# Mixer of an adaLN-mLSTM layer: token norm, zero weight and skip bias leave POOL, and the denominator enters the head norm under its root

## The chip, the cores and the metric

The kernel runs as one program on one core of a Trainium2 chip. It drives five instruction streams: PE (TensorE, matmuls), DVE (VectorE), ACT (ScalarE), POOL (GpSimd) and SP (SyncE, which only issues DMAs here). The metric is the device time of one execution in microseconds, smaller is better. The kernel before took 1393.86 us, the median of three executions (1393.83, 1393.86 and 1397.29). The profiler recorded a separate execution.

## The reference, cut to what matters

One layer works on 4096 tokens of width 256: an mLSTM token mixer whose input and output are modulated by a condition (six rows `mod[0..5]` for each batch half), then a mixture of experts. The change touches only the mixer and the token that it hands to the experts.

```
xn   = layernorm(x) * ln_g + ln_b           # of the modulated, normed token
r_t  = xn @ W_up_r.T + b_up_r               # gate branch, 512 wide
x_c  = silu(conv(xn @ W_up_l.T + b_up_l))
x_skip = x_c @ W_skip.T + b_skip            # 512 wide
num, den  = mLSTM over 256 tokens, 8 heads of 64;  den = max(n.q, 1)
h    = sigmoid(x_t @ W_o.T + b_o) * (num / den)
hn   = layernorm(h, per head) * mh_g + mh_b # eps 1e-6
out  = (hn + x_skip) * silu(r_t)
mixer result = out @ W_down.T + b_down + x
token for the experts = layernorm(result) * mod[4] + mod[3]
layer output = result + mod[5] * (experts + zero_weight * token)
```

The zero weight is the sum of the routing weights that fell to eight experts that return the token itself.

## The kernel before, in words

The tokens are cut into 8 groups of 512, each of 4 tiles of 128 tokens (tokens on the 128 partitions). A group has a **front** (layer norm, input transposes, projections of the whole group) and four **steps** s = 0 to 3, one for each tile. The mixer is a software pipeline written out by hand. One body works on the four steps of group g and on the front of group g+1. The first body is followed by three passes of a loop of two bodies (six loop bodies), then by a last body without a front and a rest that drains the pipeline. At each step four tiles are in work, one behind the other:

- lag 0: scores, decay and weighting of the tile (`weigh` on DVE), and the token-major projections r, o, v and skip (`by_token` on PE; each is one PSUM bank, 128x512);
- lag 1: `mix` (PE multiplies the weighted scores and the state; DVE sums numerator and denominator and centres each head), then the head norm: ACT squares, DVE sums the squares to `hvar`, ACT takes Ln and Exp for `hrstd`, DVE multiplies (`head_out`), and `gate_out` makes (hn * mh_g + skip) * silu(r), on POOL in every body but the rest;
- lag 2: the output is transposed on PE, multiplied by `w_down`, `mixer_out` on DVE adds the residual and takes the statistics, `out_norm` makes the normed token;
- lag 3: the token is transposed, its logits computed, and `route` on DVE chooses experts and weights; POOL adds the zero experts' share.

In step s = 2 (LN_STEP) the front's layer norm runs too: `layer_norm_h` on DVE makes the modulated token `z` for the four tiles, POOL's `residual` turns `z` into the residual in three operations of 128x1024, and `layer_norm_out` on DVE writes the second norm. In s = 0 POOL splits the front's activations into a high and a low 16-bit half; in s = 1 DVE computes the gates' running sums.

Every engine goes through its list in program order. Order between engines, and between two dependent instructions of one engine, is by counting semaphores. `link` on DVE makes the next instruction wait until the one given has finished. `settle` on POOL is a 128x1 dummy between two dependent operations (L1351 in the profile). The eight PSUM banks go to the jobs in the order of PE's list, so PE can run at most eight jobs ahead of the engines that empty the banks.

All biases of r and o enter through a matmul with a matrix of ones over 64 rows (L828): row 0 of the bias tile holds the high half, row 32 the low half, the others are zero. Skip's bias is added on POOL (L1432) after ACT has copied the bank. The lines that matter in the profile:

- DVE: `weigh` L1622 to L1627, `mix` L1634 to L1653 (maximum L1647, reciprocal L1648, numerator times reciprocal L1649, times sigmoid L1650, head sums L1651), `head_norm` L1657, `out_norm` L1694, `head_out` L1661, `route` L1706 to L1724, `layer_norm_h` L1542 to L1546, its statistics L1549, `layer_norm_out` L1560, the gates' sums L1587 to L1606.
- POOL: residual L1358, L1361, L1363; token times `mod[4]` L1406, plus `mod[3]` L1409; `gate_out` L1415, L1418, L1420; zero share times `mod[5]` L1427, plus the mixer's result L1429; skip plus bias L1432.
- PE: bias L828, projections L517, score L853, mix L874, L882, L890, output transposes L898, token transposes L911.

## Time and profile before

The profiled execution took 1395.16 us, of which 1392.1 us are the span from its first to its last instruction; 3.06 us lie around it. That is 1.30 us over the median of 1393.86 us.

| stretch of the span | us | what runs |
| --- | --- | --- |
| 0 to 108.39 | 108.39 | conditions, weights, first front |
| 108.39 to 201.81 | 93.42 | first body |
| 201.81 to 889.64 | 687.83 | six loop bodies |
| 889.64 to 954.76 | 65.12 | last body |
| 954.76 to 1016.00 | 61.24 | rest of the mixer |
| 1016.00 to 1392.10 | 376.10 | experts |

| engine | busy us over the whole span | share |
| --- | --- | --- |
| PE | 1187.7 | 85% |
| DVE | 1046.8 | 75% |
| POOL | 650.3 | 47% |
| ACT | 598.4 | 43% |

Busy time is that of the engine's recorded instructions; an instruction that is held back by another engine after it has started counts as busy, so the same instruction can show a longer duration in one place than in another. In the windows below, the first is all six loop bodies, the other two are the steps s = 2 and s = 3 of one group as PE goes through them. PEclk is the clock that TensorE was granted, as a share of its full 2.4 GHz; 0.50 is the lower level, 1.2 GHz.

### The profile page before, as it was taken

What the parts mean: (1) busy time and instruction counts of PE and PEld (TensorE: products, weight loads), DVE (VectorE), ACT (ScalarE), POOL (GpSimd) and SP (SyncE); (2) the same over time, 40 slices, a digit from 0 to 9 for tenths busy, and PEclk for the clock granted to TensorE, in tenths of its full rate; (3) what the DMA queues carried; (4) which work ended last, traced back from release to release, by engine and by line L of the source; (5) the groups of instructions that cost most, each with busy time, mean ns of one, the idle gap of its engine ahead of it and who ended that gap; (6) DMA issues with size and microseconds to landing.
All of it is one profiled execution on the core that took longest, in us unless ns stands there. A gap on an engine that the chain in (4) does not pass through costs nothing.

```text
span 1392.1 us, 25824 instructions
## 1 busy us (share of the span) xinstructions
PE 1187.7 (85%) x7538; PEld 727.1 (52%) x7539; DVE 1046.8 (75%) x2333; ACT 598.4 (43%) x1243; POOL 650.3 (47%) x715
## 2 busy tenths in 40 slices
PE   6569999999899979989989997997439898999991
PEld 2225556556555546655555655665415455655551
DVE  6374986986986797788598789898667766666677
ACT  2427356346534626634553572563132233333330
POOL 0524464455543555345455455353359934443403
PEclk9789999899889989989998997998559999999996
DMA  9101010010110001001010100103243312222225
GB/s 353 31 0 39 1 35 30 16 47 17 32 44 22 17 17 58 21 16 48 18 32 23 40 20 13 63 28 118 74 144 124 113 34 40 48 41 47 40 53 196
DMA packets 62514, 74.95 MB, mean 54 GB/s; under 512 B 11188, under 2 KB 54844, under 8 KB 61636
## 3 DMA queue, kind: packets, MB, share of 16 engines
q1 hardware_dynamic: 55220, 63.64, 13.9%
q0 software_dynamic: 6144, 8.92, 3.9%
q8 instruction: 54, 0.88, 0.3%
q10 hardware_dynamic: 1040, 1.05, 0.2%
q14 instruction: 56, 0.46, 0.1%
HBM read 47.37 MB, written 26.49 MB: 53 GB/s over the span
## 4 chain that ended last, share of the span: by engine, by line
PE 40%; DVE 27%; issue 17%; POOL 8%; ACT 3%; DMA 2%; DVEq 1%; SPq 1%; POOLq 0%; ACTq 0%
PE bank L517 12%; PE bank L1013 7%; PE bank L1023 4%; PE bank L890 4%; PE bank L874 3%; PE bank L1047 2%; DVE arena L1560 2%; PE bank L853 2%; DVE arena L1649 1%; DVE arena L1650 1%; PE bank L882 1%; DVE arena L1651 1%; POOL arena L1468 1%; POOL arena L1373 1%; PE bank L748 1%
## 5 line engine op out<-in xcount | busy, mean ns | idle before, releaser
L517 PE MATMUL bank<-arena 128*128 128x512 f16 (+3 forms) x2592 | 537.0, 365 | 21.6 <-DVE arena L1850 14.7
L517 PEld LDWEIGHTS bank<-arena 128*128 128x128 f16 (+1 forms) x2592 | 243.2, 103 | 279.2 <-issue 42.8
L1013 PE MATMUL bank<-arena 128*128 x720 | 175.8, 387 | 20.4 <-issue 19.7
L1351 POOL TENSOR_TENSOR arena<-arena 128x1 f32<-128x1 f32 x121 | 30.2, 249 | 307.1 <-DVE arena L1694 219.8
L1944 DVE SCALAR_TENSOR_TENSOR arena<-bank,gate_w,arena 128x256 f32 x240 | 104.6, 477 | 25.8 <-issue 24.9
L1013 PEld LDWEIGHTS bank<-arena 128*128 x720 | 68.9, 99 | 91.7 <-issue 30.3
L874 PE MATMUL bank<-arena 64*128 64x65 f32 x512 | 61.7, 309 | 40.5 <-DVE arena L1622 40.2
L1023 PE MATMUL bank<-arena 128*128 x720 | 88.6, 273 | 0.5 <-DVE arena L1984 0.5
L1176 ACT ACTIVATE arena<-arena 128x512 f32<-128x512 f32 x32 | 20.2, 632 | 151.6 <-DVE arena L1653 151.5
L890 PE MATMUL bank<-arena 128*128 128x65 f32 x512 | 83.6, 331 | 0.0
L1023 PEld LDWEIGHTS bank<-arena 128*128 128x128 f16 x720 | 70.2, 98 | 22.8 <-issue 3.1
L874 PEld LDWEIGHTS bank<-arena 64*128 64x128 f32 x512 | 56.8, 217 | 47.2 <-DVE arena L1622 43.8
L890 PEld LDWEIGHTS bank<-arena 128*128 128x128 f32 x512 | 78.6, 242 | 2.6
L1373 POOL TENSOR_TENSOR arena<-arena 128x512 f16<-128x512 f32 x32 | 34.6, 1091 | 92.1 <-ACT arena L1127 92.1
L1358 POOL TENSOR_TENSOR arena<-arena 128x1024 f32<-128x1024 f32 x9 | 21.6, 2397 | 116.7 <-DVE arena L1546 116.7
L1340 ACT CAST arena<-arena 128x512 f16<-128x512 f32 x60 | 37.1, 618 | 90.5 <-DVE arena L1979 90.5
L1168 ACT ACTIVATE arena<-bank,arena 128x128 f32<-128x128 f32 x256 | 70.2, 406 | 11.4 <-PE bank L853 7.4
L1336 ACT ACTIVATE arena<-bank 128x512 f32<-128x512 f32 x60 | 35.8, 597 | 86.8 <-PE bank L1013 86.8
L853 PE MATMUL bank<-arena 64*128 64x128 f32 x512 | 58.5, 298 | 13.3 <-ACT arena L1207 13.3
L1979 DVE TENSOR_TENSOR arena<-arena,bank 128x512 f32<-128x512 f32 x60 | 41.2, 686 | 35.8 <-PE bank L1013 32.3
L853 PEld LDWEIGHTS bank<-arena 64*128 64x128 f32 x512 | 51.9, 199 | 17.0 <-ACT arena L1207 14.3
L1622 DVE TENSOR_TENSOR arena<-bank,arena 128x512 f32<-128x512 f32 x64 | 41.4, 684 | 25.1 <-ACT arena L1168 20.7
(265 smaller groups left out, 2400.2 us busy)
## 6 DMA issues: line engine op xcount, KB each, us to landing
arena<-in_ew SPq DMA_DIRECT2D x32, 384.0 KB, 3.0
arena<-in_x SPq DMA_DIRECT2D x10, 512.0 KB, 4.5
res_dram<-arena SPq DMA_DIRECT2D x9, 512.0 KB, 3.2
arena<-res_dram SPq DMA_DIRECT2D x32, 128.0 KB, 2.1
tok_dram<-arena SPq DMA_DIRECT2D x32, 128.0 KB, 1.9
tok_rows<-arena SPq DMA_DIRECT2D x32, 128.0 KB, 1.9
x_res<-arena SPq DMA_DIRECT2D x32, 128.0 KB, 1.8
arena<-x_res SPq DMA_DIRECT2D x8, 512.0 KB, 5.5
```

What stands on the lines that cost most here:

```text
L517: mm = eng.matmul(o, xa if w_moving else wa, wa if w_moving else xa, start=start and n == 1, stop=stop and n == last)
L853: mm = pe.matmul(o[:, i * P:(i + 1) * P], head(kT[odd], h)[:, sl], head(qT[odd], h)[:, sl], start=True, stop=True)
L874: mm = pe.matmul(o[:, i * HV:(i + 1) * HV], head(qT[odd], h)[:, sl], head(state, h), start=True, stop=True)
L890: mm = pe.matmul(o[:, i * HV:(i + 1) * HV], dec_w[t % 2][par][:, i * P:(i + 1) * P], v_ext[t % 2][:, 2 * i + par, :], start=True, stop=True)
L1013: mm = pe.matmul(o, row_of(w[wi][:, :, at:at + EI]), tok_groups[:, bass.ds(g, 1), xi, k, :, :].rearrange("p g b n -> p (g b) n"), start=(n ...
L1023: mm = pe.matmul(bank[:, 4 + half, h * D:(h + 1) * D], x[r][:, b * P:(b + 1) * P], row_of(w[wi][:, :, KD * 2 * EI:EW]), start=(m == 0), st ...
L1168: ins = nc.scalar.activation(dec_w[t % 2][par][:, i * P:(i + 1) * P], src(seg, f"X{t}{p}")[:, i * P:(i + 1) * P], ACT.Exp, bias=gate_cols[ ...
L1340: nc.scalar.copy(act_hi[r], sig_g[r]).then_inc(hi_done, 1)
L1373: nc.gpsimd.tensor_tensor(xc[odd][1][:, m, :], whole[:, m % 2, :], xc[odd][0][:, m, :], ALU.subtract).then_inc(xc_lo, 1)
L1622: drained(nc.vector.tensor_tensor(w, src(seg, f"S{t}{p}"), w, ALU.mult))
L1944: ins = nc.vector.scalar_tensor_tensor(acc_b, bank[:, 4 + half, h * D:(h + 1) * D], gates[:, bass.ds(at + b * (E_R + 1), 1)], acc_b, ALU.m ...
L1979: nc.vector.tensor_tensor(sig_g[r], sig_g[r], bank[:, 2 * r + 1, :], ALU.mult).then_inc(mul_done, 1)
```

## The change

Five edits, all in the mixer and its set-up:

1. **Skip bias.** `mh_b + b_skip` is split into a high and a low half ahead of the loop, like the biases of r and o, and enters skip's bank through a bias matmul. POOL's addition is gone, and `gate_out` waits for ACT's copy of skip itself. The matrix of ones has 128 rows instead of 64, and so has every bias matmul.
2. **Token norm.** `out_norm` becomes two fused operations on DVE: (x - mean) * `mod[4]`, then * rstd + `mod[3]`. POOL's two operations and two settles are gone.
3. **Zero weight.** `route`'s last operation multiplies by the weight and by `mod[5]` at once; POOL keeps only the addition of the mixer's result.
4. **Denominator.** The reciprocal and the multiplication by it are gone: the numerator times the sigmoid is centred as it is, and `den * den * 64e-6` is added to `hvar` before the root, in place of the constant epsilon of ACT's Ln (a head norm's result does not change when its input and the root of its epsilon are scaled alike).
5. **`layer_norm_h`.** Four tensor_scalar and two 128x1024 tensor_tensor become four and four scalar_tensor_tensor of 128x256; the first four no longer wait for the rstd.

```diff
-                    pe.matmul(o, ones16[0:64, :], bias[0:64, :], start=True, stop=False)
+                    pe.matmul(o, ones16[:, :], bias, start=True, stop=False)
...
-                nc.scalar.activation(hln, hvar, ACT.Ln, bias=consts[:, 1:2], scale=1.0 / HD).then_inc(hrstd_ready, 1)
+                nc.scalar.activation(hln, hvar, ACT.Ln, scale=1.0 / HD).then_inc(hrstd_ready, 1)
...
-                    if t2:
-
-                        g, _, t, n = t2
-                        y = tok[t % 2]
-                        pool.wait_ge(tok0_ready, n + 1)
-                        settle(2)
-                        nc.gpsimd.tensor_tensor(y, y, modulation(4, g), ALU.mult).then_inc(tok_chain, 1)
-                        pool.wait_ge(tok_chain, n + 1)
-                        settle(3)
-                        nc.gpsimd.tensor_tensor(y, y, modulation(3, g), ALU.add).then_inc(tok_ready, 1)
...
-                        pool.wait_ge(skip_ready, n + 1)
+                        wait_drained(pool, b.seg, f"skip{t}", t == TPG - 1)
...
-                        settle(1)
-                        nc.gpsimd.tensor_tensor(y, y, modulation(5, g), ALU.mult).then_inc(x_fin_chain, 1)
-                        pool.wait_ge(x_fin_chain, n + 1)
...
-                    if t0:
-                        wait_drained(pool, b.seg, f"skip{s}")
-                        nc.gpsimd.tensor_tensor(skip[s % 2], skip[s % 2], skip_b, ALU.add).then_inc(skip_ready, 1)
...
-                    ins = nc.vector.tensor_scalar(z[:, t, :], x_in[:, t, :], mv1[:, t, 0:1], rstd1[:, t:t + 1],
-                                                  ALU.subtract, ALU.mult)
+                    ins = nc.vector.scalar_tensor_tensor(z[:, t, :], x_in[:, t, :], mv1[:, t, 0:1], ca, ALU.subtract, ALU.mult)
                 link(ins)
-                link(nc.vector.tensor_tensor(z, z, ca, ALU.mult))
-                nc.vector.tensor_tensor(z, z, sa, ALU.add).then_inc(h_ready, 1)
+                dve.wait_ge(ln_rstd, g * 4 + 2)
+                for t in range(TPG):
+                    ins = nc.vector.scalar_tensor_tensor(z[:, t, :], z[:, t, :], rstd1[:, t:t + 1], sa, ALU.mult, ALU.add)
+                ins.then_inc(h_ready, 1)
...
-                link(nc.vector.tensor_scalar(den, num[:, :, HD], 1.0, None, ALU.max))
-                link(nc.vector.reciprocal(rden, den))
-                link(nc.vector.tensor_tensor(by_head(hh), num[:, :, 0:HD], per_head(rden, HD), ALU.mult))
-                link(nc.vector.tensor_tensor(hh, hh, sig_o[t % 2], ALU.mult))
+                nc.vector.tensor_scalar(den, num[:, :, HD], 1.0, None, ALU.max)
+                link(nc.vector.tensor_tensor(by_head(hh), num[:, :, 0:HD], by_head(sig_o[t % 2]), ALU.mult))
+                nc.vector.scalar_tensor_tensor(den_eps, den, HD * EPS_IN, den, ALU.mult, ALU.mult)
...
-                nc.vector.tensor_reduce(hvar, by_head(outt[t % 2]), AX.X, ALU.add).then_inc(var_ready, 1)
+                link(nc.vector.tensor_reduce(hvar, by_head(outt[t % 2]), AX.X, ALU.add))
+                nc.vector.tensor_tensor(hvar, hvar, den_eps, ALU.add).then_inc(var_ready, 1)
...
+                y = tok[t % 2]
+                dve.wait_ge(var3_ready, n + 1)
+                dve.wait_ge(row_stored[t % 2], g * 32 + t // 2 * 16)
+                link(nc.vector.scalar_tensor_tensor(y, xo[t % 2], mv3[:, 0:1], modulation(4, g), ALU.subtract, ALU.mult))
                 dve.wait_ge(rstd3_ready, 2 * n + 2)
-                dve.wait_ge(row_stored[t % 2], g * 32 + t // 2 * 16)
-                nc.vector.tensor_scalar(tok[t % 2], xo[t % 2], mv3[:, 0:1], rstd3, ALU.subtract, ALU.mult).then_inc(tok0_ready, 1)
+                nc.vector.scalar_tensor_tensor(y, y, rstd3, modulation(3, g), ALU.mult, ALU.add).then_inc(tok_ready, 1)
...
-                nc.vector.tensor_scalar(tok0[t % 2], tok[t % 2], zero_w, None, ALU.mult).then_inc(zero_ready, 1)
+                nc.vector.scalar_tensor_tensor(tok0[t % 2], tok[t % 2], zero_w, modulation(5, g), ALU.mult, ALU.mult).then_inc(zero_ready, 1)
...
-            for n, row in (("b_r", bias_r), ("b_o", bias_o)):
+            dve.wait_ge(loads["mh_b"], 16)
+            dve.wait_ge(loads["b_skip"], 16)
+            link(nc.vector.tensor_tensor(raw["b_skip"], raw["mh_b"], raw["b_skip"], ALU.add))
+            for n, row in (("b_r", bias_r), ("b_o", bias_o), ("b_skip", bias_skip)):
                 link(nc.vector.tensor_copy(raw_hi, raw[n]))
                 link(nc.vector.tensor_tensor(raw_lo, raw[n], raw_hi, ALU.subtract))
                 link(nc.vector.tensor_copy(row[0:1, :], raw_hi[0:1, :]))
                 link(nc.vector.tensor_copy(row[32:33, :], raw_lo[32:33, :]))
-            dve.wait_ge(loads["mh_b"], 16)
-            dve.wait_ge(loads["b_skip"], 16)
-            nc.vector.tensor_tensor(skip_b, skip_b, raw["b_skip"], ALU.add)
```

The line numbers move by some twenty. The first place is DVE in the end of `mix`, in every step. L1647 to L1652 of the kernel before are the maximum, the reciprocal, the two multiplications, the head sums and their scaling; the REGISTER_ALU between them belong to the links.

```order
L1647 TENSOR_SCALAR arena<-arena 128x8
L1518 REGISTER_ALU
L1648 RECIPROCAL arena<-arena 128x8
L1518 REGISTER_ALU
L1649 TENSOR_TENSOR arena<-arena 128x512
L1518 REGISTER_ALU
L1650 TENSOR_TENSOR arena<-arena 128x512
L1518 REGISTER_ALU
L1651 TENSOR_REDUCE arena<-arena 128x8
```

The same place in the changed kernel; L1629 is the small fused operation that makes the scaled square of the denominator.

```order
L1627 TENSOR_SCALAR arena<-arena 128x8
L1628 TENSOR_TENSOR arena<-arena 128x512
L1498 REGISTER_ALU
L1629 SCALAR_TENSOR_TENSOR arena<-arena 128x8
L1630 TENSOR_REDUCE arena<-arena 128x8
```

Between the maximum and the head sums one of two 128x512 operations and the reciprocal are gone, and a 128x8 operation has come in. The second place is DVE a little later in the step: the sum of squares, `out_norm` and `head_out`, before:

```order
L1657 TENSOR_REDUCE arena<-arena 128x8
L1692 ISA
L1693 REGISTER_ALU
L1694 TENSOR_SCALAR arena<-arena 128x256
L1660 ISA
L1661 TENSOR_TENSOR arena<-arena 128x512
```

and in the changed kernel, where L1637 adds the denominator's term, and L1675 and L1677 are the two halves of the token norm:

```order
L1636 TENSOR_REDUCE arena<-arena 128x8
L1498 REGISTER_ALU
L1637 TENSOR_TENSOR arena<-arena 128x8
L1674 REGISTER_ALU
L1675 ISA
L1675 SCALAR_TENSOR_TENSOR arena<-arena,mod 128x256
L1498 REGISTER_ALU
L1676 ISA
L1677 ISA
L1677 SCALAR_TENSOR_TENSOR arena<-arena,mod 128x256
L1640 ISA
L1641 TENSOR_TENSOR arena<-arena 128x512
```

`head_out` now stands behind two operations with a second input of 128x256 where there was one operation with a single such input. The third place is POOL in the step s = 3 of the first body, before:

```order
L1351 TENSOR_TENSOR arena<-arena 128x1
L1406 TENSOR_TENSOR arena<-arena,mod 128x256
L1351 TENSOR_TENSOR arena<-arena 128x1
L1409 TENSOR_TENSOR arena<-arena,mod 128x256
L1415 TENSOR_TENSOR arena<-arena 128x512
L1418 TENSOR_TENSOR arena<-arena 128x512
L1420 TENSOR_TENSOR arena<-arena 128x512
L1351 TENSOR_TENSOR arena<-arena 128x1
L1427 TENSOR_TENSOR arena<-arena,mod 128x256
L1429 TENSOR_TENSOR arena<-arena 128x256
L1432 TENSOR_TENSOR arena<-arena 128x512
```

and in the changed kernel:

```order
L1401 TENSOR_TENSOR arena<-arena 128x512
L1404 TENSOR_TENSOR arena<-arena 128x512
L1406 TENSOR_TENSOR arena<-arena 128x512
L1412 TENSOR_TENSOR arena<-arena 128x256
```

POOL's `gate_out` is the first thing in the step, and one addition is left behind it.

## Rows read from the trace of the kernel before

**Rows 1.** Windows: us; busy PE, PEld, DVE, ACT, POOL; PEclk, DMA share, GB/s.
```profile
201.81:889.64 687.83, 633.21 (x4092) 392.96 (x4092) 552.87 (x1267) 348.52 (x748) 337.12 (x367) 0.92 0.09 29
362.93:401.47 38.54, 32.28 (x183) 20.05 (x182) 35.34 (x79) 12.77 (x30) 21.92 (x21) 0.82 0.05 15
401.47:428.08 26.61, 24.37 (x166) 14.63 (x164) 21.83 (x51) 15.60 (x36) 12.37 (x18) 0.94 0.20 62
```

**Rows 2.** Waits of PE: total us, times, longest us.
```profile
PE bank L874 <- DVE arena L1622: 40.2, 13, 6.5
```

**Rows 3.** Timeline of PE (start, length, idle before) in that group.
```profile
377.81 2.46 PE L874 MATMUL bank<-arena 64*128 64x65 f32 x14 [6.26 <-DVE arena L1622]
...
404.42 1.71 PE L853 MATMUL bank<-arena 64*128 64x128 f32 x16 [1.90 <-ACT arena L1207]
```

**Rows 4.** Windows behind the first of these two idle times.
```profile
377.80:384.50 6.70, 6.69 (x45) 6.45 (x46) 6.22 (x19) 0.51 (x2) 4.00 (x6) 0.50 0.01 2
384.50:391.00 6.50, 6.50 (x35) 3.96 (x35) 5.04 (x12) 0.63 (x1) 0.00 (x0) 0.65 0.01 1
```

**Rows 5.** Single lines of DVE: shortest/median/longest ns, first and last start.
```profile
L1627 DVE TENSOR_TENSOR arena<-arena x32: 701/1707/1727, 113.4 to 956.6; 128x520 f32<-128x520 f32 x32
L1718 DVE CAST picked<-arena x32: 180/1180/1295, 203.5 to 1010.9; 128x32 f32 x24, 128x32 f16<-128x32 f32 x8
L1591 DVE TENSOR_TENSOR_SCAN arena<-arena x8: 1273/1502/2052, 88.9 to 831.5; 8x512 f32<-8x512 f32 x8
L1593 DVE COPY arena<-arena x8: 158/1042/1054, 91.4 to 834.7; 8x4 f32<-8x4 f32 x8
L1929 DVE SCALAR_TENSOR_TENSOR mod<-mod,arena x1: 485/485/485, 1031.8 to 1031.8; 128x256 f32<-128x256 f32 x1
```

**Rows 6.** Timeline of DVE, end of mix in s = 2.
```profile
386.08 0.20 DVE L1648 RECIPROCAL arena<-arena 128x8 f32<-128x8 f32 x1
...
387.05 0.69 DVE L1650 TENSOR_TENSOR arena<-arena 128x512 f32<-128x512 f32 x1
```

**Rows 7.** Timeline of DVE, layer norm and token norm in s = 2.
```profile
389.31 1.38 DVE L1542 TENSOR_SCALAR arena<-arena 128x256 f32<-128x256 f32 x4
...
393.64 1.41 DVE L1549 BATCH_NORM_STATS2 arena<-arena 128x6 f32<-128x256 f32 x4
...
397.74 1.23 DVE L1694 TENSOR_SCALAR arena<-arena 128x256 f32<-128x256 f32 x1
398.88 0.68 DVE L1661 TENSOR_TENSOR arena<-arena 128x512 f32<-128x512 f32 x1
399.48 4.36 DVE L1560 TENSOR_SCALAR arena<-arena 128x256 f32<-128x256 f32 x4
```

**Rows 8.** Timeline of POOL in the same stretch, residual and gate_out.
```profile
396.46 2.35 POOL L1361 TENSOR_TENSOR arena<-arena,mod 128x1024 f32<-128x1024 f32 x1
398.89 2.88 POOL L1363 TENSOR_TENSOR arena<-arena 128x1024 f32<-128x1024 f32 x1
...
405.04 1.27 POOL L1418 TENSOR_TENSOR arena<-arena 128x512 f32<-128x512 f32 x1
```

**Rows 9.** Timeline of PE around one bias matmul.
```profile
340.67 1.24 PE L517 MATMUL bank<-arena 128*128 128x512 f16 x5
341.84 0.39 PE L828 MATMUL bank<-arena,ones 64*128 64x512 f16 x1
342.16 1.04 PE L517 MATMUL bank<-arena 128*128 128x512 f16 x4
```

**Rows 10.** Timeline of DVE ahead of the loop: bias split, then skip's bias.
```profile
75.61 0.43 DVE L1830 CAST arena<-arena 128x512 f16<-128x512 f32 x1
...
77.43 0.69 DVE L1836 TENSOR_TENSOR arena<-arena 128x512 f32<-128x512 f32 x1
```

**Rows 11.** Timeline of PE in the rest.
```profile
975.94 1.09 PE L898 MATMUL bank<-ident,arena 128*128 128x128 f32 x4 [7.45 <-POOL arena L1420]
995.61 1.08 PE L898 MATMUL bank<-ident,arena 128*128 128x128 f32 x4 [7.90 <-DVE arena L1672]
```

33 lines of the change are left out of this document (15 added, 18 removed).

## The prediction, made before the changed kernel ran

> **What bounds the kernel now.** I read the windows by stage first, then the idle times of PE, and then went along the instructions that end them. In the windows the six loop bodies are 687.83 us, 114.64 each, half of the span; PE is busy 633.21 of them at a mean clock of 0.92, DVE 552.87, POOL 337.12 [rows 1]. So PE is the bound where it runs, but two of a group's four steps hold idle time and a reduced clock: s = 2 lasts 38.54 us with PE busy 32.28 at clock 0.82, s = 3 lasts 26.61 with PE busy 24.37 at 0.94 [rows 1]. The list of waits names the larger one: PE's mix (L874) waits for DVE's weigh (L1622), 40.2 us in 13 waits [rows 2]. The timeline of PE shows it in this group as 6.26 us at 377.81, and the second one as 1.90 us at 404.42, where the score matmul waits for ACT's softmax of the routing, which DVE's L1706 starts [rows 3]. Behind the first wait the clock is 0.50 for 6.70 us and 0.65 for 6.50 us [rows 4]: 0.50 x 6.70 + 0.35 x 6.50 = 5.6 us of PE's work lost. Behind the second it is (1 - 0.94) x 26.61 = 1.6 us.
>
> So a group's period follows this path: DVE through the tail of s = 0 and all of s = 1 until weigh; PE through mix; DVE through s = 2 until routing; PE through s = 3, s = 0 and part of s = 1 until DVE depends on it again. What the change takes from POOL counts only where POOL held DVE on this path. It does hold it: L1627 has a median of 1.71 us and a shortest case of 0.70, the routing's cast L1718 1.18 and 0.18, the scan L1591 1.50 and 1.27, the copy L1593 1.04 and 0.16 [rows 5]. L1694 at 397.74 starts while POOL's L1361 runs, and ends at 398.97, just after that one's end at 398.81 [rows 7, 8]: a DVE instruction of such a kind waits for the running POOL operation.
>
> **The change part by part**, in a loop body, DVE up to weigh:
> - Skip bias off POOL: L1627 falls from 1.71 to 0.70. I count half, -0.55, as the output's low half behind it is released by ACT. Upper bound -1.0, lower 0.
> - Mix: from L1648's start to L1650's is 386.08 to 387.05, 0.97 us, and goes; the new 128x8 operation between multiplication and head sums is put at the 0.20 of L1648 [rows 6]. -0.8.
> - Norm until head_out: the small addition 0.20 (the same row), two fused operations at 0.48 (L1929 [rows 5]) in place of one; a plain L1694 beside no POOL work is bounded by L1542's 1.38 for four, 0.35 [rows 7]. That is 0.20 + 0.96 - 0.35 = +0.8; the first fused operation fills the wait for ACT's root, so +0.5 (0.2 to 0.8).
> - Routing: L1718 and operations like it wait for one POOL operation each. POOL loses two 128x256 operations and two settles ahead of gate_out there, but gate_out's three of about 1.27 us [rows 8] stay. One blocked operation fewer, 1.18 - 0.18 = 1.0, of which I take -0.75 (-1.0 to 0).
> - Gates' sums: POOL's L1427 and L1432 go, L1429 stays. L1591 and L1593 fall to their shortest, (1.50 - 1.27) + (1.04 - 0.16) = -1.1 (0 to -1.6 with a second scan).
> - The zero weight's fused operation, 0.48 for 0.35: +0.13.
>
> Sum until weigh: -0.55 - 0.8 + 0.5 - 0.75 - 1.1 + 0.13 = -2.6. PE's wait of 6.26 becomes about 3.7. The mix behind it runs under a low clock, and ends the sooner the shorter the wait; I take -0.6 of the 5.6 us as gain (0 to -3).
>
> In s = 2: mix -0.8. layer_norm_h takes 389.31 to 393.64, 4.33 us [rows 7]; eight fused operations at a spacing of 0.41 (between L1542's 0.35 and L1929's 0.48) and a link are 3.4, so -0.9 (-1.7 to -0.3). The Trainium skill (VectorE: DVE Perf Modes, The perf-mode tier table) puts a 32-bit tensor_scalar at twice the speed of a tensor_tensor, 1227 against 2293 ns for 2048 elements; if a fused operation with a second tensor goes by the slower line, each of the eight takes 0.13 us more than a tensor_scalar, 0.48 in all, and this edit gives -0.5 instead; L1929's 0.485 agrees with that, and which of the two holds when they follow one another no row shows.
>
> Then comes the part that costs. POOL's residual starts when z is ready, and its three operations follow one another closely: L1361 ends at 398.81, L1363 starts at 398.89 [rows 8]. Before, L1694 and L1661 both slipped through between them, and head_out ended at 399.56, 5.9 us after z. Now the first fused operation slips through, the second waits for the first to finish, finds L1363 running and waits for its end (401.77, 8.1 us after z), and head_out ends about 0.7 later, 8.8 after z: +2.9 (bounds: 0 if both slip through, +2.9 as nothing of the residual is left behind L1363). Behind it stands layer_norm_out, 4.36 us, most of it until now the wait for L1363; it now meets gate_out, which starts with head_out's end, three operations of 1.27 with one DVE operation between each: I leave it at 4.36 (1.6 without any wait, 5.5 if it waits for all three). ACT's softmax and PE's score follow the routing behind it.
>
> Release of s = 3: -2.6 - 0.6 - 0.8 - 0.9 + 2.9 = -2.0.
>
> PE: five L517 of 0.39 end-to-end take 1.24, a spacing of 0.21; from the last of them (341.52) over L828 to the next L517 at 342.16 is 0.64, where two spacings would be 0.42 [rows 9]. So a bias over 64 rows costs some 0.2 us more than a full one, presumably because its weights are not loaded ahead. Eight of them in a group give -1.6 (0 to -1.6), four new ones for skip cost 4 x 0.21 = +0.85: -0.7, of which I take -0.5, since only the stretches in which PE is the bound count.
>
> A group: -2.5; six loop bodies: -15. First body, with two of its four steps like these: -1.5. Ahead of the loop one more bias is split, 75.61 to 77.43 = 1.8 us, on DVE in the stretch for which PE waits [rows 10], and layer_norm_h gives back 0.8: +1. Last body: three steps in which DVE is the bound, each -0.8 (mix) + 0.5 - 0.75 - 0.55 and more POOL time gone, about -1.5: -4.5. Rest: PE's idle times are 7.45 us behind POOL's gate_out and 7.90 behind DVE's [rows 11]; gate_out no longer stands behind the token's two operations (-1.0 against the norm's +0.5), mix -0.8 in each, and behind the last tile POOL's part of the token and of the zero share goes, put at 1 us each like gate_out's advance: -5 (-2 to -6). The experts are not touched.
>
> Sum: -15 - 1.5 + 1 - 4.5 - 5 = -25. From the profiled 1395.16 that is 1370; the profiled execution was 1.30 over the median, so 1369 for a median. I say 1370.
>
> **Rivals.**
> A. As above, 1370 (1355 to 1383).
> B. The loop gains nothing: the release of s = 3 comes out even (0 for the routing, the gates' sums and L1627, as gate_out moves into the room that the other POOL work leaves). Then only ends and set-up count, -10: 1384. For it: POOL still carries gate_out beside the same DVE work. Against it: mix's 0.97 us is plainly on the path.
> C. Slower. At the start of s = 3 the wait of 1.90 grows, since PE comes earlier and layer_norm_out waits for all of gate_out (5.5 for 4.36, release at -0.8). With some 3 us less until weigh the wait is above 4 us, and then the clock falls as it did behind 6.26 us, 5.6 lost instead of 1.6. A group: -0.8 - 0.5 + 4.0 = +2.7, six of them +16, and first body the same +2.7, set-up +1, ends -9.5: 1405. It decides from about 4 us at L853. The Trainium skill (SBUF — State Buffer, Who interferes with whom) says that a DVE instruction with two SBUF inputs and a GpSimd instruction that reads SBUF exclude each other, and that the one behind is fully blocked; that speaks against every fused operation beside the residual, and L1694's end behind L1361 agrees.
> D. Larger: the wait at L874 shrinks so far that the clock stays up there. Then the 5.6 us come back for the most part: -6.5 a group, -39, with the others -10: 1346. For it: 1.71 and 1.18 us cases are many. Against it: 3.7 us are still left by my sum.
>
> **How the numbers follow.** A 0.52, B 0.18, C 0.13, D 0.13, anything else 0.04. The range takes in B, and D's place, and stops short of C: 1346 to 1392. A difference of 0.3% (4.2 us) is what a measurement can tell from none. Faster by more: A, D and most of B, 0.81. Within: rest of B and some between B and C, 0.08. Slower: most of C, 0.11.
>
> **What would show it.** In the changed profile: bias matmuls with a spacing of 0.21; L1627's successor near 0.70; mix 0.8 shorter; PE's wait before L874 at 3 to 4 us; in s = 2 the second fused operation ending with the residual's last, and the routing's start some 2 us earlier against weigh's former place; PE's wait before L853 at 2 to 4 us with a clock in s = 3 above 0.90. POOL's busy time in the loop should fall clearly below its 337.12 us [rows 1]. I am wrong if s = 3 runs at a clock near 0.82, or if DVE takes longer from squares to head_out than I take it in every step.

## The result: 1344.79 us, a ratio of 0.964, twice the forecast gain

The changed kernel takes 1344.79 us, the median of four executions from 1337.98 to 1348.38; the kernel before takes 1394.05 beside it. The ratio is 0.9636 with a 95% interval of 0.9594 to 0.9678. The forecast was 1370 with a range of 1346 to 1392, so the kernel is 25 us faster than forecast and just outside the range.

The profiled execution of the changed kernel took 1348.38 us, with a span of 1346.6. Against the 1395.16 of before that is -46.8 us, which the windows distribute like this:

| stretch | before | after | difference | forecast |
| --- | --- | --- | --- | --- |
| ahead of the loop | 108.39 | 108.86 | +0.5 | +1 |
| first body | 93.42 | 88.31 | -5.1 | -1.5 |
| six loop bodies | 687.83 | 657.97 | -29.9 | -15 |
| last body, to the output transpose that waits | 65.12 | 60.25 | -4.9 | -4.5 |
| rest of the mixer, to the first index matmul | 59.98 | 55.02 | -5.0 | -5 |
| index and experts | 377.36 | 376.19 | -1.2 | 0 |
| around the span | 3.06 | 1.78 | -1.3 | 0 |

Two rows carry nearly all of the miss: the loop bodies and the first body. First the rows of the changed kernel that answer to [rows 1]: the six loop bodies, then s = 2 and s = 3 of one group; the columns are the same.

```profile
197.17:855.14 657.97, 618.81 (x4116) 391.61 (x4117) 502.31 (x1307) 345.95 (x748) 223.60 (x199) 0.93 0.10 31
...
352.82:386.64 33.82, 30.11 (x184) 18.99 (x183) 31.93 (x81) 11.92 (x27) 15.92 (x16) 0.90 0.05 17
386.64:415.78 29.14, 25.10 (x166) 16.22 (x165) 21.59 (x58) 15.50 (x36) 7.93 (x7) 0.88 0.18 57
```

POOL's busy time in the loop fell from 337.12 to 223.60 us and DVE's from 552.87 to 502.31. In the group shown s = 2 is 4.7 us shorter and s = 3 2.5 us longer. The list of waits answers to [rows 2], PE's timeline to [rows 3]:

```profile
PE bank L870 <- DVE arena L1602: 23.7, 8, 3.7
```

```profile
364.73 1.89 PE L870 MATMUL bank<-arena 64*128 64x65 f32 x16 [3.71 <-DVE arena L1602]
...
391.43 3.10 PE L849 MATMUL bank<-arena 64*128 64x128 f32 x16 [3.74 <-ACT arena L1203]
```

The wait before mix is 3.71 us where 3.7 was forecast, and there are 8 such waits where there were 13. The wait before the score is 3.74 us here and 2.5 in the mean of the six groups (2.2 before). The windows behind the two waits, which answer to [rows 4]:

```profile
364.70:371.40 6.70, 6.67 (x50) 6.36 (x51) 6.30 (x20) 0.51 (x2) 4.02 (x6) 0.60 0.01 4
371.40:377.90 6.50, 6.50 (x39) 3.58 (x38) 6.10 (x16) 0.63 (x1) 0.03 (x1) 0.88 0.00 0
391.43:398.03 6.60, 6.60 (x28) 4.22 (x29) 4.60 (x18) 6.09 (x14) 0.72 (x1) 0.59 0.19 59
```

Behind the first wait the clock is 0.60 and 0.88, where it was 0.50 and 0.65: 3.5 us of PE's work lost instead of 5.6. Part of that gain is lost again behind the second wait, at 0.59. This group is not the mean: over the six groups, the lower clock (a step's length times one less its granted clock) cost 4.8 us in s = 2 where it had cost 6.0, and 2.6 us in s = 3 where it had cost 2.0.

The single lines of DVE that answer to [rows 5]: all 32 instances of the first are now at 0.70 us, and the copy at 0.16 is no longer held. The cast is still held in most places, as gate_out stayed on POOL.

```profile
L1607 DVE TENSOR_TENSOR arena<-arena x32: 701/701/703, 113.7 to 918.2; 128x520 f32<-128x520 f32 x32
L1701 DVE CAST picked<-arena x32: 180/1176/1187, 198.3 to 967.7; 128x32 f32 x24, 128x32 f16<-128x32 f32 x8
L1571 DVE TENSOR_TENSOR_SCAN arena<-arena x8: 1273/1273/2048, 89.4 to 798.4; 8x512 f32<-8x512 f32 x8
L1573 DVE COPY arena<-arena x8: 157/157/158, 91.8 to 800.8; 8x4 f32<-8x4 f32 x8
```

DVE and POOL in s = 2, answering to [rows 7, 8]; L1525 is the second half of the layer norm, L1529 the statistics that begin when z is ready, L1677 the second half of the token norm, L1641 head_out, L1540 layer_norm_out:

```profile
374.22 1.67 DVE L1521 SCALAR_TENSOR_TENSOR arena<-arena,mod 128x256 f32<-128x256 f32 x4
376.11 1.68 DVE L1525 SCALAR_TENSOR_TENSOR arena<-arena,mod 128x256 f32<-128x256 f32 x4 [0.23 <-DVE arena L1521]
377.82 1.41 DVE L1529 BATCH_NORM_STATS2 arena<-arena 128x6 f32<-128x256 f32 x4
...
383.56 2.33 DVE L1677 SCALAR_TENSOR_TENSOR arena<-arena,mod 128x256 f32<-128x256 f32 x1 [0.16 <-DVE arena L1675]
385.82 0.68 DVE L1641 TENSOR_TENSOR arena<-arena 128x512 f32<-128x512 f32 x1
386.42 4.43 DVE L1540 TENSOR_SCALAR arena<-arena 128x256 f32<-128x256 f32 x4
```

```profile
383.07 2.55 POOL L1359 TENSOR_TENSOR arena<-arena 128x1024 f32<-128x1024 f32 x1
386.58 1.37 POOL L1401 TENSOR_TENSOR arena<-arena 128x512 f32<-128x512 f32 x1 [0.96 <-DVE arena L1641]
```

The end of mix, a bias matmul with what follows it, and PE's idle times in the rest, which answer to [rows 6, 9, 11]:

```profile
371.80 0.17 DVE L1627 TENSOR_SCALAR arena<-arena 128x8 f32<-128x8 f32 x1
371.88 0.69 DVE L1628 TENSOR_TENSOR arena<-arena 128x512 f32<-128x512 f32 x1
...
373.61 0.69 DVE L1632 TENSOR_TENSOR arena<-arena 128x512 f32<-128x512 f32 x1
```

```profile
420.59 0.38 PE L824 MATMUL bank<-arena,ones 128*128 128x512 f16 x1
420.81 1.46 PE L513 MATMUL bank<-arena 128*128 128x512 f16 x6
```

```profile
934.10 1.09 PE L894 MATMUL bank<-ident,arena 128*128 128x128 f32 x4 [5.33 <-POOL arena L1406]
952.22 1.08 PE L894 MATMUL bank<-ident,arena 128*128 128x128 f32 x4 [6.35 <-DVE arena L1652]
```

The multiplication by the sigmoid follows the maximum at once, the matmul behind a bias comes 0.22 us after it (0.32 before), and the idle times are 2.1 and 1.6 us shorter. Of the lock in s = 2: the second fused operation starts at 383.56 while the residual's last operation runs, and ends at 385.89, behind that one's end at 385.62. It takes 2.33 us in s = 2 of all six loop bodies and 0.48 in the other steps. head_out ends 8.7 us after z is ready (386.50 - 377.82).

Where the loop's 29.9 us went is seen in the steps. The table gives the length of each step of the six loop bodies, from one first matmul of a step, that with the mask (L840 before, L836 after), to the next:

| | s = 0 | s = 1 | s = 2 | s = 3 | body |
| --- | --- | --- | --- | --- | --- |
| before, mean of six | 24.37 | 25.60 | 37.58 | 27.08 | 114.64 |
| after, mean of six | 22.46 | 24.56 | 34.99 | 27.65 | 109.66 |
| difference | -1.91 | -1.04 | -2.59 | +0.57 | -4.98 |
| before, the third and fifth body | 27.85, 27.75 | | | | |
| before, the first body of the six | | 28.27 | | | |

s = 2 and s = 3 together gave 2.0 us a group, an undisturbed s = 0 gave 0.2 and an undisturbed s = 1 0.5: 2.7 us where the forecast had 2.5. That they come out so near is in part luck. In the mean of the six groups PE's wait before mix fell by 2.1 us (5.8 to 3.7) where one group gave the forecast 2.6, the clock behind it gave 1.1 for the 0.6 that was taken, and s = 3 grew by 0.57, for which the sum had nothing. The other 13.5 us of the loop come from three steps: two of the six bodies before had an s = 0 of 27.8 instead of 22.66, and one an s = 1 of 28.27 instead of 25.05. These were not in the forecast, and they are gone. The two bodies are those that start after a jump back to the loop's beginning. Rows of the kernel before that were not read for the forecast, first DVE, then PE, behind the first of the two jumps (428.08 is the start of the step):

```profile
434.20 0.69 DVE L1622 TENSOR_TENSOR arena<-bank,arena 128x512 f32<-128x512 f32 x1 [2.81 <-ACT arena L1168]
436.92 0.69 DVE L1622 TENSOR_TENSOR arena<-bank,arena 128x512 f32<-128x512 f32 x1 [2.02 <-issue]
```

```profile
437.66 1.70 PE L874 MATMUL bank<-arena 64*128 64x65 f32 x16 [1.80 <-DVE arena L1622]
439.29 0.69 PE L882 MATMUL bank<-arena 128*64 128x65 f32 x16
439.90 3.37 PE L890 MATMUL bank<-arena 128*128 128x65 f32 x16
```

Windows of the same columns as [rows 1]: first in the disturbed s = 1, then behind the wait of 1.80:

```profile
238.90:245.70 6.80, 6.80 (x36) 5.11 (x36) 6.28 (x15) 1.77 (x3) 0.00 (x0) 0.50 0.15 49
440.30:447.10 6.80, 6.80 (x24) 4.08 (x24) 5.23 (x13) 0.92 (x2) 0.00 (x0) 0.50 0.00 0
```

DVE is held 2.02 us between two instructions by nothing that the profile shows ("issue"), PE idles 1.80 us, and then L890 takes 3.37 us where it takes 2.00 in the steps that are not disturbed. The step is 5.2 us longer: 1.8 of idle time, 3.4 of a lower clock (6.8 us at 0.50). In the disturbed s = 1 PE has no wait above 0.1 us, and yet the clock is at 0.50 for 6.8 us there too, which is its 3.2 us.

### The profile page after: what moved, and what is told of

Its sections match the earlier page's. It is cut to its first block, busy times and chain, and to the rows that moved or that the text cites. A ratio compares the mean times of both kernels' runs of the same rounds, so it can differ in the third digit from the quotient of the medians.

```text
span 1346.6 us, 25684 instructions
## 1 busy us (share of the span) xinstructions
PE 1162.5 (86%) x7570; PEld 721.5 (54%) x7571; DVE 986.0 (73%) x2389; ACT 595.2 (44%) x1243; POOL 501.4 (37%) x491
## 3 DMA queue, kind: packets, MB, share of 16 engines
q10 hardware_dynamic: 1040, 1.05, 0.2%
## 4 chain that ended last, share of the span: by engine, by line
PE 52%; DVE 22%; issue 14%; POOL 4%; ACT 4%; DVEq 2%; DMA 2%; SPq 1%; POOLq 0%; ACTq 0%
PE bank L513 22%; PE bank L1009 6%; PE bank L886 4%; PE bank L849 3%; PE bank L870 3%; PE bank L1019 3%; PE bank L1043 3%; DVE arena L1540 2%; POOL arena L1448 1%; PE bank L878 1%; PE bank L824 1%; POOL consts L1440 1%; DVE arena L1969 1%; PE bank L744 1%; DVE arena L1525 1%
## 5 line engine op out<-in xcount | busy, mean ns | idle before, releaser
L513 PEld LDWEIGHTS bank<-arena 128*128 128x128 f16 (+1 forms) x2592 | 248.9, 102 | 282.3 <-issue 25.9
L1401 POOL TENSOR_TENSOR arena<-arena 128x512 f32<-128x512 f32 x31 | 40.0, 1292 | 287.9 <-DVE arena L1641 287.9
L1929 DVE SCALAR_TENSOR_TENSOR arena<-bank,gate_w,arena 128x256 f32 x240 | 104.6, 477 | 27.8 <-issue 26.4
L870 PE MATMUL bank<-arena 64*128 64x65 f32 x512 | 57.7, 298 | 23.9 <-DVE arena L1602 23.7
L886 PE MATMUL bank<-arena 128*128 128x65 f32 x512 | 77.4, 314 | 0.0
L886 PEld LDWEIGHTS bank<-arena 128*128 128x128 f32 x512 | 72.6, 226 | 2.6
L849 PE MATMUL bank<-arena 64*128 64x128 f32 x512 | 58.6, 298 | 14.9 <-ACT arena L1203 14.9
L870 PEld LDWEIGHTS bank<-arena 64*128 64x128 f32 x512 | 52.9, 206 | 30.2 <-DVE arena L1602 26.7
L1656 DVE TENSOR_TENSOR arena<-bank,arena 128x512 f16<-128x512 f32 x32 | 22.1, 689 | 58.7 <-ACT arena L1188 58.7
L849 PEld LDWEIGHTS bank<-arena 64*128 64x128 f32 x512 | 52.1, 199 | 18.6 <-ACT arena L1203 15.9
```

The costliest lines, as they stand in the source:

```text
L513: mm = eng.matmul(o, xa if w_moving else wa, wa if w_moving else xa, start=start and n == 1, stop=stop and n == last)
L849: mm = pe.matmul(o[:, i * P:(i + 1) * P], head(kT[odd], h)[:, sl], head(qT[odd], h)[:, sl], start=True, stop=True)
L870: mm = pe.matmul(o[:, i * HV:(i + 1) * HV], head(qT[odd], h)[:, sl], head(state, h), start=True, stop=True)
L886: mm = pe.matmul(o[:, i * HV:(i + 1) * HV], dec_w[t % 2][par][:, i * P:(i + 1) * P], v_ext[t % 2][:, 2 * i + par, :], start=True, stop=True)
L1401: nc.gpsimd.tensor_tensor(o, o, mh_g, ALU.mult).then_inc(out_chain, 1)
L1929: ins = nc.vector.scalar_tensor_tensor(acc_b, bank[:, 4 + half, h * D:(h + 1) * D], gates[:, bass.ds(at + b * (E_R + 1), 1)], acc_b, ALU.m ...
```

## The experiments

Fifteen kernels were run. The first four add one edit each to the kernel before, the later four take one edit each out of the changed kernel; the others are on the place of the loop's code, on the clock, and on what the s = 2 lock still costs. Ratios are against the kernel before, run on the same chip. The runs come from four chips, on which the kernel before had medians of 1393.98, 1392.45, 1394.19 and 1396.54 us; so where times from two chips are compared, what the ratios give stands beside the difference, and the two can be some 4 us apart.

### One edit alone

The denominator:

```diff
-                link(nc.vector.reciprocal(rden, den))
-                link(nc.vector.tensor_tensor(by_head(hh), num[:, :, 0:HD], per_head(rden, HD), ALU.mult))
-                link(nc.vector.tensor_tensor(hh, hh, sig_o[t % 2], ALU.mult))
+                link(nc.vector.tensor_tensor(by_head(hh), num[:, :, 0:HD], by_head(sig_o[t % 2]), ALU.mult))
+                nc.vector.scalar_tensor_tensor(den_eps, den, HD * EPS_IN, den, ALU.mult, ALU.mult)
...
+                nc.vector.tensor_tensor(hvar, hvar, den_eps, ALU.add).then_inc(var_ready, 1)
```

> The kernel before with the denominator's edit alone (no reciprocal, den squared into the head variance). Theory W (the prediction's working holds for DVE; what it missed is that PE loses a low-clock stretch behind every idle time, short ones too): mix 0.97 us shorter and the norm some 0.1 us longer, twice in a group on the path from s = 1 to s = 2, so -1.5 us a group, -12 with the ends: about 1382 us; the idle times at the loop's back edge stay (s = 0 of two loop bodies near 27.8 us), as DVE's code ahead of the loop is as long as before. Rival P (the back edge's idle time went because there is less DVE work in the step): s = 0 of all loop bodies near 22.6 us, about 1372 us.

Measured: 1382.10 us, ratio 0.9905 (0.9880 to 0.9929). s = 0 of the third and fifth loop body are 28.91 and 26.99: less work in the step did not remove the idle time at the jump. Theory W by the time and the jumps; but of the 12 us by which the profiled execution is shorter only 3.8 lie in the six loop bodies, where W had 1.5 a group, 3.0 in the first body and 4.3 behind the loop.

The layer norm (four tensor_scalar and two wide tensor_tensor become eight fused operations, as in the diff of the change):

> The kernel before with the layer norm's edit alone (eight fused operations of 128x256). Theory W: 0.7 us less in s = 2 of each group and once ahead of the loop, no more: about -6, 1388 us, if the back edge stays as it is; DVE's code ahead of the loop grows by some six instructions, and if the back edge's idle time hangs on where the loop's code begins it may go, and then 1378 us. Rival P: the back edge stays whatever the code's place, 1388 us.

Measured: 1372.21 us, 0.9845 (0.9824 to 0.9866). s = 0 is 22.66 to 22.70 in all six bodies, though this edit does nothing in s = 0. A body is 111.68 us. That is below both of theory W's figures. The larger part of its 22 us comes from the idle times at the jump; beside the run with the 14 memsets below, which removes these alone, it is 7 us (10 by the ratios), of which s = 3 of each body has 1.0 (25.65 for 26.65).

Token norm and zero weight off POOL:

> The kernel before with the token norm and the zero weight taken off POOL, nothing else. Theory W: up to weigh -1.0 (one blocked routing operation and the gates' sums), +0.5 (two fused operations) and in s = 2 +2.9 behind the residual, so a group 0 to +2; the ends gain 5: 1385 to 1400 us, and s = 3 with a longer wait before its score than before (2.2 us mean). Rival Q (POOL's relief is what the whole gain came from, the lock in s = 2 costs nothing): 1365 us or less.

Measured: 1391.36 us, 0.9974 (0.9957 to 0.9990). The idle times at the jump are gone here too (22.66 in all bodies), so alone these two edits cost about as much as that gave, 12 us beside the run with the 14 memsets (8 by the ratios): a body is 115.17 us, with s = 3 at 31.07. PE's list of waits and one of the six places show rival C of the prediction at work:

```profile
PE bank L853 <- ACT arena L1207: 30.2, 6, 5.5
```

```profile
405.28 3.10 PE L853 MATMUL bank<-arena 64*128 64x128 f32 x16 [5.50 <-ACT arena L1207]
```

The wait before the score is 5.0 us in the mean of six where it was 2.2, and the matmuls behind it run at the lower clock (3.10 us where [rows 3] have 1.71).

Skip's bias by matmul, and all bias matmuls over 128 rows:

> The kernel before with skip's bias as a matmul and all bias matmuls over 128 rows, nothing else. Theory W: PE 0.7 us a group less, L1627 and the gates' sums 1 to 1.5 less on the path, so PE's wait before mix in s = 2 falls from 5.8 to about 4.5 us; with the two short idle times of the first body gone or not: -12 to -18, 1376 to 1382 us. Rival Q' (the skip bias was hidden on POOL anyway): -4, 1390 us.

Measured: 1381.63 us, 0.9900 (0.9874 to 0.9926), in the range of theory W, but not by its mechanism: PE's wait before mix in s = 2 is 5.8 us in all six groups, where W had it fall to about 4.5. Of the loop's 12.2 us, 7.4 are in s = 0, mostly at the jumps, and 3.2 in the s = 1 that was disturbed before. The first body is 98.27 us in the profile, that of the slowest execution (1387.60), 4.9 longer than before: PE waits 2.68 us for POOL's gate_out at the start of s = 3, the clock is at 0.50 for 13.5 us behind it, and s = 3 takes 32.05 us for 24.79, while s = 2 is 2.5 shorter. Behind the second jump DVE comes later than in the other kernels (its last operation ahead of the jump starts 3.5 us into the step); PE idles only 0.32 us and another 0.09, and s = 0 is 26.57 us for 22.46:

```profile
661.57 0.43 PE L911 MATMUL bank<-ident,arena 128*128 128x128 f32 x2 [0.32 <-DVE arena L1619]
662.09 1.70 PE L874 MATMUL bank<-arena 64*128 64x65 f32 x16
663.72 0.69 PE L882 MATMUL bank<-arena 128*64 128x65 f32 x16
664.34 3.37 PE L890 MATMUL bank<-arena 128*128 128x65 f32 x16
667.50 0.63 PE L828 MATMUL bank<-arena,ones 128*128 128x512 f16 x1
```

### The place of the loop's code

The kernel before with 14 small memsets on DVE ahead of everything:

```diff
             nc.vector.memset(consts[:, 0:1], EPS_OUT)
+            for i in range(14):
+                nc.vector.memset(zap[:, i:i + 1], 0.0)
```

> The kernel before with 14 memsets of 128x1 on DVE at the program's very start, where DVE waits for data; nothing in the loop changes, but DVE's loop code begins as many instructions further on as in the changed kernel. Theory C (the idle time of PE at the loop's back edge comes from where DVE's loop code lies): s = 0 of all six loop bodies near 22.7 us instead of 27.8 in two of them, about 10 us less, 1384 us. Rival P (it went because the steps hold less work): as before, 1394 us.

Measured: 1379.06 us, 0.9914 (0.9880 to 0.9948). s = 0 is 22.65 to 22.66 in all six bodies. Not one instruction of the loop was changed, and it is 11.1 us shorter in the profiles. DVE's second L1622 behind the first jump follows the first at once (the two are merged in one row):

```profile
433.63 1.29 DVE L1622 TENSOR_TENSOR arena<-bank,arena 128x512 f32<-128x512 f32 x2 [2.84 <-ACT arena L1118]
```

So 13 us, as much as the denominator's or skip's edit gives alone, could be had without any of the five. The denominator's edit with the same memsets:

> The kernel before with the denominator's edit and the 14 memsets on DVE at the program's start. The denominator's edit alone kept DVE's loop code in its old place and kept the idle time at the back edge (s = 0 at 28.91 and 26.99 us). Theory C (place of the code): s = 0 at 22.66 in all six loop bodies, 1369 to 1373 us. Rival P (something in the loop's work): as without the memsets, 1382 us.

Measured: 1379.94 us, 0.9880 (0.9861 to 0.9899); s = 0 at 22.65 to 22.66 throughout. Place of the code again, for the steps. But the time is 7 us above theory C's, and only 2 us below the run without memsets (3.5 by the ratios): s = 3 grew from 26.56 to 27.48 and gave back about half of what s = 0 won.

The reverse, the changed kernel with DVE's loop code moved back, in two runs that leave out the biases of r, o and skip. Places are counted in DVE's list of instructions: the loop begins at 269 in the kernel before, at 283 in the changed one. In the first run it began at 270:

> The changed kernel without the split of the three row biases ahead of the loop (the biases of r, o and skip are left out), which moves DVE's loop code back to within one instruction of its place in the kernel before. Theory C: DVE is late after the loop's back edge again, PE idles in s = 0 of two loop bodies, each 3 to 5 us longer; with some 2 to 5 us saved ahead of the loop, 1345 to 1352 us. Rival P: s = 0 stays at 22.46, 1340 to 1343 us.

Measured: 1346.96 us, 0.9686 (0.9647 to 0.9724), s = 0 at 22.45 in all bodies: theory C's time, but rival P's steps. The second run moved it to 269. (Ahead of the first body the two are 5.6 and 6.5 us shorter than the changed kernel, as the split is gone, so they are compared by their steps.)

> The changed kernel without the split of the row biases (the biases of r, o and skip are left out and their tiles share one zero tile), so that DVE's loop code begins at the listed place of the kernel before, 269, where it was 270 in the run before. Theory C in its strict form (this place alone brings the idle time): s = 0 of two loop bodies at 26 us or more, 1350 us or more. Rival C' (the place matters only where DVE comes to the back edge as late as in the kernel before): s = 0 at 22.46 throughout, 1340 to 1347 us.

Measured: 1343.83 us, 0.9614 (0.9590 to 0.9638). Now the hold is back, in DVE and PE behind the first jump:

```profile
416.73 1.29 DVE L1601 TENSOR_TENSOR arena<-bank,arena 128x512 f32<-128x512 f32 x2 [5.08 <-PE bank L893]
```

```profile
417.55 0.43 PE L906 MATMUL bank<-ident,arena 128*128 128x128 f32 x2 [1.08 <-DVE arena L1601]
```

DVE idles 5.08 us behind the jump, 2 more than the 3.12 of the run before, and 5.22 behind the second. s = 0 is 27.33 behind the first jump, but 22.92 behind the second, where DVE had come so early that the hold was nearly covered (its last operation ahead of the jump started 0.8 us into the step, 2.0 at the first jump). So both halves are true: the hold hangs on the place of the code, as one instruction more or less decides, and its price on how early DVE comes to the jump. The kernel before and the one with the denominator's edit alone, both at 269, fit in: with the last operation at 3.0, 2.5 and 2.1 us PE idles 1.80, 1.25 and 0.93 us. At another place coming late costs nothing: with the 14 memsets the last operation starts at 3.0 too, and s = 0 is 22.66.

The traces show where DVE stops. They hold all of DVE's records in order, register operations included. Counted from the program's start, the loop begins at record 315 in the kernel before and with the denominator's edit alone, at 318 in this run, at 319 in the run before and at 335 in the changed kernel. In all six jumps of the first three DVE stops between records 318 and 319, for 2.4 to 2.6 us; in their first pass, into which no jump leads, the same two records are 0.5 us apart. So it is not the loop's start that is bad but a fixed boundary in DVE's list: a loop that begins up to four records ahead of it pays a second stop after the one at the jump, and in the kernels whose loop begins at or behind it there is none. The traces also hold packets of instructions (queue q14, 8 KB each); that DVE waits for one at the boundary would fit, but no row says for which engine a packet was.

The loop was not slower for the hold: s = 3 fell to 26.24 us from 27.61 in the mean, a body took 109.77 for 109.69. The kernel before had the bad place and came late (L1724 starts 3.0 us into the step); the changed kernel has another place, and its last operation starts at 1.0.

### What a short idle time costs

The changed kernel with four linked memsets of 128x512 in weigh of s = 0:

```diff
+                if t == 0:
+                    for _ in range(4):
+                        link(nc.vector.memset(hh, 0.0))
```

> The changed kernel with four linked memsets of 128x512 on DVE in weigh of s = 0, about 2.1 us, in a step in which PE does not wait now and DVE idles later on; PE should then idle some 0.8 us ahead of the mix's second part. Theory K (an idle time well below 1 us already costs PE a stretch at the lower clock): s = 0 grows by 0.8 plus 2 to 3.4 us, in all eight bodies, +22 to +34: 1367 to 1379 us. Rival N (PE loses the idle time alone): +0.8 in each, about 1351 us.

Measured: 1358.13 us, 0.9770 (0.9726 to 0.9814). Neither: in four of the six bodies PE did not wait at all (22.46), the memsets lay beside work. Behind the two jumps PE idled 1.31 and 1.17 us, and s = 0 was 27.64 and 27.55. With six memsets:

> The changed kernel with six linked memsets (3.9 us) where the run before had four, in weigh of s = 0: PE should now idle 0.5 to 1.5 us ahead of mix in s = 0 of every body, not only behind the back edge. Theory K (short idle times cost PE a stretch at the lower clock): s = 0 at 26 us or more in all loop bodies, six times +3.5 to +5, the kernel at 1366 to 1376 us. Rival N (the idle time alone): s = 0 at 23.0 to 24.0 us, at or below 1358 us.

Measured: 1363.89 us, 0.9756 (0.9736 to 0.9777). Again PE waited only behind the jumps, 2.63 and 2.71 us, with s = 0 at 30.56 and 30.62; elsewhere 22.74. The wait between is missing, so theory K was not tested where it was meant to be. The jumps of all these runs bear on it, though; where both jumps of a run are alike, one is shown:

| run | idle time of PE (us) | s = 0 | undisturbed | excess less idle time |
| --- | --- | --- | --- | --- |
| skip's bias alone | 0.32 | 26.57 | 22.46 | 3.8 |
| denominator alone | 0.93 | 26.99 | 22.66 | 3.4 |
| place 269 | 1.08 | 27.33 | 22.45 | 3.8 |
| denominator alone | 1.25 | 28.91 | 22.66 | 5.0 |
| four memsets | 1.31 | 27.64 | 22.46 | 3.9 |
| before | 1.80 | 27.85 | 22.66 | 3.4 |
| six memsets | 2.63 | 30.56 | 22.73 | 5.2 |

Ahead of mix in s = 0 the clock fell each time, and 0.32 us (with 0.09 behind it) cost as much clock as 1.80. But the idle time alone does not decide. In the same run, with skip's edit alone, the third loop body has the same two idle times ahead of the same two lines, in s = 1, and the clock stays up. First that place and the window behind it, then the window behind the jump:

```profile
464.94 0.44 PE L911 MATMUL bank<-ident,arena 128*128 128x128 f32 x2 [0.32 <-DVE arena L1619]
```

```profile
465.00:480.00 15.00, 14.91 (x116) 9.65 (x116) 12.19 (x29) 7.85 (x17) 3.07 (x6) 1.00 0.13 38
664.70:671.50 6.80, 6.80 (x25) 4.27 (x25) 6.13 (x15) 1.94 (x3) 0.00 (x0) 0.50 0.00 0
```

Waits at the start of a loop body, 0.30 to 1.05 us in these traces, never cost clock. Ahead of the score in s = 3 a wait of 1.37 us cost clock in the run with the layer norm's edit alone, and waits of 1.59 and 1.82 us, with skip's and with the denominator's edit alone, did not. And the s = 1 that was disturbed in the kernel before lost its 3.4 us behind 0.08 us. So at the jumps the loss hardly hangs on the idle time; but whether the clock falls is not told by the length of a short idle time, and what else decides it is not shown.

### One edit taken out of the changed kernel

> The changed kernel with the reciprocal and its multiplication back (all other edits kept). Alone on the kernel before, the denominator's edit gave 12 us. Theory S (the edits add up, place of code aside): 1357 us. Rival X (they work only together, as each shortens the same DVE path between weigh of s = 1 and routing of s = 2, behind which PE waits): more than alone, 1360 to 1368 us, with PE's wait before mix in s = 2 near 5 us.

Measured: 1362.61 us, 0.9754 (0.9719 to 0.9790): 17.8 us slower than the changed kernel (16 by the ratios), against 12 alone. Rival X; PE's longest wait before mix is 4.5 us.

> The changed kernel with the old layer_norm_h. Alone, beside a kernel before whose loop code was moved (1379 us), that edit gave 7 us. Theory S: 1352 us. Rival X: 1355 us or more, s = 3 longer by more than 1 us in a group.

Measured: 1353.24 us, 0.9691 (0.9655 to 0.9727): 8.5 us slower (8 by the ratios); s = 3 longer by 1.5 us. The time is nearer to theory S, the step is rival X's.

> The changed kernel with the token norm as before (one tensor_scalar on DVE, multiplication and addition on POOL). Alone, token norm and zero weight together cost 12 us against the kernel before with moved loop code, all of it in s = 3 (31.07 us for 26.66). Theory S: the token norm on DVE is a loss in any company, and without it the kernel takes 1330 to 1338 us. Rival X: it pays once skip's bias is off POOL, since gate_out is then first in the step: 1350 to 1358 us.

Measured: 1353.18 us, 0.9706 (0.9670 to 0.9743): 8.4 us slower (10 by the ratios). Rival X. The edit that, with the zero weight, cost 8 to 12 us beside a kernel before with moved code is worth 8 to 10 in company. Without it s = 3 is shorter (25.79 for 27.65 in the mean), as the lock in s = 2 is away (the token norm's one operation on DVE takes 0.40 us there), but s = 1 and s = 2 are longer by 1.2 and 1.1, the last body is 1.9 us longer to its last score, and the ends lose POOL's two operations again.

> The changed kernel with skip's bias back on POOL and the bias matmuls over 64 rows. Alone that edit gave 12 us against the kernel before, of which one back edge's idle time is 5. Theory S: 1352 to 1357 us. Rival X: 1360 us or more, with the two short idle times of the first body (s = 2 at 29.6, s = 3 at 24.8 us) back, and L1627 at 1.7 us again.

Measured: 1364.65 us, 0.9786 (0.9756 to 0.9816): 19.9 us slower (21 by the ratios), against 12 alone. That is rival X's time without its signs: s = 2 and s = 3 of the first body are 27.06 and 23.00, so of its two longer steps one is back in small part only, and L1627's counterpart stays at 0.70 us. What is longer is s = 2 and s = 3 of the loop bodies, by 0.8 and 1.5 us, with 22.3 us of waits before the score for 14.9.

The four leave-one-out differences sum to 54.5 us, a little over the whole. The four single edits sum to 48.6, but there the place of the code is counted in two of them and in part in a third; beside the kernel before with moved code (1379 us) the layer norm gives 7 to 10 and token norm with zero weight cost 8 to 12. So the edits help one another. That this is because they shorten one path with a wait of PE at each end fits the waits of these runs (28.6 us before mix without the denominator's edit, 27.1 without skip's, 23.7 with all), but was argued, not isolated.

### The lock that is left

In the changed kernel head_out of s = 2 waits for the residual. This run takes the residual's first operation off POOL: the down projection's bias enters its bank by a matmul, as skip's does.

```diff
+                pe.matmul(o[:, 0:D], ones16[:, :], bias_down, start=True, stop=False)
                 wait_drained(pe, seg, f"OT{t}")
...
-                nc.gpsimd.tensor_tensor(res, z, down_b.unsqueeze(1).broadcast_to([P, TPG, D]), ALU.add).then_inc(res_chain, 1)
-                pool.wait_ge(res_chain, g * 2 + 1)
                 settle(0)
-                nc.gpsimd.tensor_tensor(res, res, ga, ALU.mult).then_inc(res_chain, 1)
+                nc.gpsimd.tensor_tensor(res, z, ga, ALU.mult).then_inc(res_chain, 2)
```

> The changed kernel with the down projection's bias taken off POOL as well: it enters the bank by a matmul of 128x256, and the residual is two operations of 128x1024 instead of three. Theory L (the lock behind the residual sets the start of s = 3): the second fused operation of the token norm in s = 2 is released 2.4 us earlier, head_out and routing too, and PE's wait before the score in s = 3 goes from 2.5 us mean to about 0.5; with the clock behind it 2.4 to 4 us a group, -17 to -28 for seven groups, +3.5 for 32 bias matmuls, +1.5 ahead of the loop: 1322 to 1333 us. Rival M (the lock moves on to gate_out, or the PE wait is set elsewhere): within 4 us of the changed kernel.

Measured: 1324.07 us, ratio to the kernel before 0.9518 (0.9486 to 0.9550), the best of all, 20.7 us below the changed kernel (16 by the ratios). Theory L. DVE and POOL in s = 2, the same place of the same group:

```profile
378.25 2.41 POOL L1359 TENSOR_TENSOR arena<-arena 128x1024 f32<-128x1024 f32 x1
```

```profile
375.49 1.41 DVE L1529 BATCH_NORM_STATS2 arena<-arena 128x6 f32<-128x256 f32 x4
...
381.24 0.48 DVE L1677 SCALAR_TENSOR_TENSOR arena<-arena,mod 128x256 f32<-128x256 f32 x1 [0.16 <-DVE arena L1675]
381.64 0.68 DVE L1641 TENSOR_TENSOR arena<-arena 128x512 f32<-128x512 f32 x1
382.24 3.28 DVE L1540 TENSOR_SCALAR arena<-arena 128x256 f32<-128x256 f32 x4
```

The residual ends at 380.66, ahead of the second fused operation, which takes 0.48 us for 2.33; head_out ends 6.8 us after z for 8.7. The wait before the score, 14.9 us over the changed kernel's loop, is down to 0.8:

```profile
PE bank L850 <- ACT arena L1205: 0.8, 2, 0.6
```

s = 3 falls from 27.65 to 23.06 us in the mean, a body from 109.66 to 105.53.

## Why the prediction was wrong, step by step

**What held.** The terms of the sum, where one can read them in the changed trace:

| step | forecast | measured |
| --- | --- | --- |
| bias matmul to the next | 0.21 | 0.22 (L824 at 420.59, next at 420.81) |
| mix, maximum to the last multiplication | -0.8 | -1.0 (2.82 to 1.81 in s = 2) |
| squares' sum to head_out's start | +0.5 | +0.43 (1.30 to 1.73 in s = 1) |
| routing in s = 1 | -0.75 | -1.28 (5.96 to 4.68) |
| gates' sums | -1.1 | -1.07 (8.22 to 7.15) |
| PE's wait before mix | 3.7 | 3.71 |
| layer_norm_h | -0.9 | -0.73 (4.33 to 3.60) |
| z to head_out's end in s = 2 | 8.8 | 8.7 |
| layer_norm_out | 4.36 | 4.43 |
| last body, rest | -4.5, -5 | -4.9, -5.0 |

The lock in s = 2 came as described, in all six groups: L1677, which has two tensor inputs, takes 2.33 us beside the residual and 0.48 elsewhere. With the exclusion of a DVE operation with two SBUF inputs and a GpSimd operation that reads SBUF, as the Trainium skill (SBUF — State Buffer, Who interferes with whom) states it, the trace agrees by these 2.33 us; L1694, which the prediction named for it, has one tensor input.

Four fused operations in a row take 1.67 us, a spacing of 0.40, where 0.41 was put. The estimate by the Trainium skill (VectorE: DVE Perf Modes, The perf-mode tier table) was -0.5 for this edit; the measured -0.73 lies between it and the -0.9 of the rows.

That a bias over 64 rows is dearer because its weights are not loaded ahead, a presumption in the prediction, fits the trace: in all 64 places of the kernel before PE's weight load for L828 starts together with its matmul, and in the changed kernel that for L824 starts 0.11 us ahead in the median. No run takes this apart from the rest of skip's edit.

**What missed: the extent of "two of a group's four steps hold idle time".** This is the step that failed. The forecast took one group, 315 to 428, for all six, and it happened to be one without a jump and without a disturbed s = 1. The list of waits had said so: 13 waits before mix [rows 2] are seven more than one for each loop body. Two of these lie behind the jumps, one in the first body, which has a second idle time behind POOL's gate_out, one in the last, and three are of 0.16 us. With them the sum has three terms that it lacked: 10.3 us for s = 0 of two loop bodies, 3.2 for s = 1 of one, and some 3.6 more for the first body, whose s = 2 and s = 3 fell from 29.63 to 26.40 and from 24.79 to 22.80. Together 17 of the 22 us by which the profiled execution beat the sum, by the windows; the remaining 5 are 1.4 in the loop's undisturbed steps, 0.9 ahead of the loop and in the last body, 1.2 in the experts and 1.3 around the span. That the s = 0 of two bodies hung on the place of DVE's code is shown by the runs with the memsets. The 3.2 us of the disturbed s = 1 can be put down to no edit: with the memsets alone, which leave the loop as it was, that step is 25.00 us, and with the denominator's edit alone, at the old place, too. In the first body the denominator's edit alone and skip's alone each take s = 2 from 29.63 to 27.1 us, and token norm with zero weight alone takes s = 3 from 24.79 to 23.33. What the place of the code is worth by itself is not a fixed part of all this: 13 us in the kernel before, 2 to 3.5 us beside the denominator's edit, nothing measurable in the changed kernel, where the wait in s = 3 gives back what s = 0 loses. So the 10.3 us are where the time went, not what it would cost to have the old place back.

**The size of a wait.** The prediction priced a lower clock by the length of the wait, 5.6 us behind 6.26 and 1.6 behind 1.90. Behind the jumps it was 3.4 to 5.2 us for 0.32 to 2.7 us of idle time. In the first body, where there is no jump, the two idle times differ: behind the 0.78 us in s = 2 the clock was at 0.50 for 3.4 us, 1.7 lost of a gain of 3.2; behind the 0.85 us in s = 3 it stayed up, and of the 2.0 us gained 0.85 are that wait and 0.75 a shorter wait at the step's end.

**The rivals.** D named the time, 1346, but not the cause: it had PE's wait before mix shrink so far that the clock stays up, and the wait is still 3.71 us with the clock down to 0.60 behind it. B did not come. C did not come with all edits, but token norm and zero weight without the other edits show C's mechanism: s = 3 of 31.07 us, with waits before the score of 4.4 to 5.5 us. The forecast that s = 3 would stay above a clock of 0.90 missed in the group shown (0.88).

**What stays open.** DVE's second stop lies at one boundary of its list, between records 318 and 319; what DVE waits for there, and behind every jump, no row says. In s = 1 of the first loop body it is the clock that fell before; why it fell behind an idle time of 0.08 us, and what decides in general whether a short idle time costs clock, is not shown either.

## What to carry to other kernels

Before one group stands for all, list the length of every pass and step, and count the waits of the list against the passes: a number that does not divide says that some passes are different. Read the granted clock behind every idle time of the matmul engine, the short ones too: here the length of a short one did not tell whether the clock fell, and where it fell at the jumps, the loss was 3.4 to 5.2 us whatever the length. So an edit that removes a wait entirely can be worth more than the wait. And an edit that moves work onto a busy engine may lose alone and gain in company; where the lock with POOL's residual is left, shortening the residual gave another 16 to 21 us on top of the five edits.

## What the runs showed of the hardware

- Behind the jump back to the loop's beginning DVE is idle for about 3 us (2.81 in the kernel before, 3.19 in the changed one, 2.84 with the memsets), where in bodies without a jump it waits 0.8 us or not at all. From the jump to DVE's next record it is 2.8 to 3.2 us in all kernels. Three kernels, whose loop begins up to four records ahead of one boundary of DVE's list, stop there for another 2.4 to 2.6 us. 14 instructions more ahead of the loop, or one, removed that.
- Behind the waits ahead of mix at the jumps, 0.32 to 2.7 us long, PE's clock was granted at its lower level, 1.2 GHz (0.50), each time, at a loss of 3.4 to 5.2 us that hardly depends on their length. Elsewhere the same 0.32 us, 0.30 to 1.05 us at the start of a body, and up to 1.82 us before the score left the clock at 2.4 GHz.
- A DVE operation of 128x256 with two tensor inputs that meets POOL's 128x1024 operation ends behind it: it takes 2.33 us, and 0.48 us when the shortened residual has ended ahead of it.
- A bias matmul whose ones lie on 64 rows is followed 0.32 us later by the next matmul, one on 128 rows 0.22 us later; the weight load of the first starts with its matmul in all 64 places, that of the second 0.11 us ahead in the median.
